# Both multi-head attentions of a four-layer gated model: ScalarE applies the norms, the share of the normed rows goes to the end of VectorE's tile

**Trace summary.** One profiled execution on the slowest core, in us unless ns is written; L12 is line 12 of the kernel. 1 busy time (PEld: TensorE's weight loads), 2 busy tenths in 40 slices (PEclk: granted clock), 3 DMA queues, 4 the chain that ended last, 5 costly groups with the idle time before them and its releaser, 6 DMA issues. The chain is left out here.

```text
span 1248.2 us, 26785 instructions
## 1 busy us (share of the span) xinstructions
PE 997.3 (80%) x8476; PEld 758.6 (61%) x8477; DVE 778.4 (62%) x1797; ACT 562.1 (45%) x1379; POOL 565.8 (45%) x717
## 2 busy tenths in 40 slices
PE   4887968887489999407999437889987969999997
PEld 3666857876357777407999413456555648887443
DVE  4576744445937998664555355355663737886876
ACT  2462323343137777343343145556651247885110
POOL 1373735566636767260000343466761237774200
PEclk9996989998779999658999758789998979997999
DMA  3363258864232111377776230000001000000000
GB/s 118 109 176 138 100 174 307 297 230 128 66 111 57 56 48 54 127 287 272 248 264 232 79 102 1 0 2 1 1 1 47 6 13 23 24 27 8 17 25 25
DMA packets 73531, 124.84 MB, mean 100 GB/s; under 512 B 15849, under 2 KB 44707, under 8 KB 73443
## 3 DMA queue, kind: packets, MB, share of 16 engines
q1 hardware_dynamic: 65859, 103.00, 24.9%
q0 software_dynamic: 7584, 20.72, 4.9%
HBM read 53.00 MB, written 24.64 MB: 62 GB/s over the span
## 5 line engine op out<-in xcount | busy, mean ns | idle before, releaser
L317 ACT ACTIVATE xnT<-bank 128x256 f32<-128x256 f32 (+1 forms) x112 | 41.5, 381 | 74.3 <-PE bank L306 73.3
L2974 POOL DMA_DIRECT2D l_results<-keep x23 | 12.5, 544 | 134.8 <-DVE keep L3077 134.8
L3349 PE MATMUL bank<-l_weights,room 128*128 x552 | 65.0, 273 | 3.8 <-DVE room L3377 2.3
L3337 PE MATMUL bank<-room,xnT 128*128 128x128 bf16 x1104 | 66.9, 221 | 0.0
L3337 PEld LDWEIGHTS bank<-room,xnT 128*128 128x128 bf16 x1104 | 65.1, 99 | 0.3
L1870 POOL TENSOR_TENSOR l2x_probs<-l2x_probs,l2x_inverse 128x333 f32<-128x333 f32 x64 | 49.1, 789 | 29.3 <-DVE l2x_inverse L1776 29.2
L2780 PE MATMUL bank<-room,l0r_placed 128*128 128x128 bf16 x936 | 59.8, 221 | 0.0
L3349 PEld LDWEIGHTS bank<-l_weights,room 128*128 128x128 bf16 x552 | 52.7, 98 | 11.8 <-issue 4.9
L2780 PEld LDWEIGHTS bank<-room,l0r_placed 128*128 128x128 bf16 x936 | 56.8, 99 | 0.5
L2565 PE MATMUL bank<-l0f_x_high,l_weights 128*128 128x256 bf16 x256 | 44.5, 296 | 12.4 <-PEq L2750 6.7
L1620 ACT ACTIVATE l2x_probs<-bank,l2x_neg_max 128x333 f32<-128x333 f32 x64 | 34.0, 536 | 43.5 <-DVE l2x_neg_max L1758 38.1
(11 more groups left out here) (446 smaller groups left out, 3123.9 us busy)
## 6 DMA issues: line engine op xcount, KB each, us to landing
xnT<-l_weights SPq DMA_DIRECT2D x23, 1024.0 KB, 5.2
l0r_placed<-l_weights SPq DMA_DIRECT2D x39, 512.0 KB, 3.4
l0w_staging<-in_L_ffn_weights SPq DMA_DIRECT2D x16, 480.0 KB, 3.5
l_weights<-in_L_ffn_weights SPq DMA_DIRECT2D x16, 384.0 KB, 3.1
room<-in_L_ffn_weights SPq DMA_DIRECT2D x12, 512.0 KB, 6.6
room<-l_rows SPq DMA_DIRECT2D x39, 128.0 KB, 3.2
l_results<-room POOLq DMA_DIRECT2D x39, 128.0 KB, 3.0
xnT<-in_L_ffn_weights SPq DMA_DIRECT2D x8, 512.0 KB, 7.8
```

The costliest lines, as they stand in the source:

```text
L317: act.activation(self.chip.xnT[:, :, span(t, P)], bank[:, 0:DIM].rearrange("p (k n) -> p k n", k=KD), ACT.Copy).then_inc(self.copied, 1)
L3337: last = pe.matmul(h_bank[u][:, m * P:(m + 1) * P], placed.parts[w][:, u, at:at + P], x[:, u, k, :], start=(s == 1), stop=(s == PARTS * KD))
L3349: last = pe.matmul(bank[:, 2 + u, 0:DIM], h[:, u, c * P:(c + 1) * P], expert_part(split[:, w, :, :], e, KD * hidden_width + c * DIM, DIM), ...
```

**Old kernel.**

- time, median of 3 runs: 1252.27 us (1249.81 to 1255.24)
- the profiled execution: own time, span of its trace: 1250.03 us, 1248.2 us
- busy over the span: TensorE, VectorE, ScalarE, GpSimd: 80%, 62%, 45%, 45%
- granted TensorE clock, mean: 0.893
- layer 1: `mixed` written by L1179, first and last of 16: 378.4 and 506.1 us
- layer 3: the same: 1028.0 and 1139.6 us

**Task.**

```python
def _layernorm(x, axis=-1, eps=1e-05):
    m = jnp.mean(x, axis=axis, keepdims=True)
    v = jnp.var(x, axis=axis, keepdims=True)
    return (x - m) / jnp.sqrt(v + eps)
...
x = x + jnp.tanh(g_xattn[1]) * _L1_xattn_ref(_layernorm(x, axis=-1), ctx_1024, ctx_1024, fside_BxS2_0, ...)
x = x + jnp.tanh(g_ffn[1]) * _L1_ffn_ref(_layernorm(x, axis=-1), ...)   # normalises its input once more; adds its input to its output
...
x = x + jnp.tanh(g_xattn[3]) * _L3_xattn_ref(_layernorm(x, axis=-1), ctx_1024, ...)
x = x + jnp.tanh(g_ffn[3]) * _L3_ffn_ref(_layernorm(x, axis=-1), ...)
```

**Change tried.** ScalarE computes the normed rows as `Identity(x * rstd + offset)`, with the offset `-mean * rstd` made by GpSimd in two more small operations per tile. In layer 1 both norms of a tile go that way, one before and one after ScalarE's exponentials; in layer 3 the only one goes before them. On VectorE the share of layer 1 is left, behind the tile's `normalise`. The other stages call the same class with `by_scalar=False` and are as before.

```diff
@@ -244,7 +244,7 @@
 
 
 
-    def __init__(self, st, banks, keep=None, keep_again=None, affine=None, share=None, depth=2):
+    def __init__(self, st, banks, keep=None, keep_again=None, affine=None, share=None, depth=2, by_scalar=False):
         self.chip, self.banks, self.depth = st.chip, banks, depth
         self.keep, self.keep_again, self.affine, self.share = keep, keep_again, affine, share
         self.xn = st.sb("xn", [P, depth, DIM])
@@ -260,6 +260,35 @@
             self.shifted, self.rstd = st.sb("both_shifted", [P, depth, 2]), st.sb("both_rstd", [P, depth, 2])
             self.main.rstd, self.twice.rstd = (self.rstd[:, :, n:n + 1].rearrange("p u a -> p (u a)") for n in range(2))
             self.twice.rstd_ready = self.main.rstd_ready
+        self.by_scalar = by_scalar
+        if by_scalar:
+            self.norms = [self.main] if self.twice is None else [self.main, self.twice]
+            if self.twice is None:
+                self.rstd = self.main.rstd[:, :].unsqueeze(2)
+            self.minus_mean = st.sb("minus_mean", [P, depth])
+            self.offset = st.sb("offset", [P, depth, len(self.norms)])
+            self.negated, self.offset_ready = st.sem("negated"), st.sem("offset_ready")
+
+    def make_offset(self, pool, t, u):
+        pool.tensor_tensor(self.minus_mean[:, u:u + 1], self.moments.mv[:, u, 0:1], self.main.constants[:, 5:6],
+                           ALU.mult).then_inc(self.negated, 1)
+        pool.wait_ge(self.main.rstd_ready, t + 1)
+        pool.wait_ge(self.negated, t + 1)
+        pool.tensor_tensor(self.offset[:, u, :], self.rstd[:, u, :],
+                           self.minus_mean[:, u:u + 1].to_broadcast([P, len(self.norms)]),
+                           ALU.mult).then_inc(self.offset_ready, 1)
+
+    def scalar_apply(self, act, t, u, n):
+        before = t - self.depth + 1
+        if n == 0:
+            wait(act, self.transposed, before)
+            if self.share is not None:
+                wait(act, self.shared, before)
+        act.wait_ge(self.x_updated, t + 1)
+        act.wait_ge(self.offset_ready, t + 1)
+        out = self.xn[:, u, :] if n == 0 else nth(self.keep_again, t)
+        act.activation(out, nth(self.chip.x, t), ACT.Identity, scale=self.rstd[:, u, n:n + 1],
+                       bias=self.offset[:, u, n:n + 1]).then_inc(self.norms[n].normed, 1)
 
     def vector_stats(self, dve, *tiles):
 
@@ -278,6 +307,9 @@
     def vector_apply_again(self, dve, t, u):
         if self.keep_again is not None:
             self.twice.apply(dve, t, u, nth(self.chip.x, t), nth(self.keep_again, t))
+        self.vector_share(dve, t, u)
+
+    def vector_share(self, dve, t, u):
         if self.share is not None:
             dve.wait_ge(self.main.normed, t + 1)
             dve.wait_ge(self.twice.normed, t + 1)
@@ -287,6 +319,8 @@
     def gpsimd(self, pool, t, u, n=1):
         if self.twice is None:
             self.main.power(pool, t, u, n)
+            if self.by_scalar:
+                self.make_offset(pool, t, u)
             return
         main, constants, shifted = self.main, self.main.constants, self.shifted[:, u, :]
         pool.wait_ge(self.moments.ready, t + 1)
@@ -466,7 +502,7 @@
 
         @block.vector
         def _(dve):
-            for n, value in enumerate((-0.5, LN_EPS, LN_EPS ** 2, 1.0, 1 + LN_EPS)):
+            for n, value in enumerate((-0.5, LN_EPS, LN_EPS ** 2, 1.0, 1 + LN_EPS, -1.0)):
                 dve.memset(chip.powers[:, n:n + 1], value).then_inc(powers_ready, 1)
 
             def arrived(g):
@@ -477,7 +513,7 @@
 
         @block.gpsimd
         def _(pool):
-            pool.wait_ge(powers_ready, 5)
+            pool.wait_ge(powers_ready, 6)
             pool.wait_ge(small_loaded, 48)
 
             tiles.gpsimd(pool)
@@ -878,7 +914,7 @@
         s_bank = [bank[:, 0, :], bank[:, 1, :]]
         p_bank = [bank[:, 2, :], bank[:, 3, :]]
         o_bank, q_bank, y_bank, n_bank = (bank[:, n, :] for n in (4, 5, 6, 7))
-        norm = NextNorm(st, [n_bank], **norm_args(st))
+        norm = NextNorm(st, [n_bank], by_scalar=True, **norm_args(st))
         clearing = Clearing(st, clear, 16) if clear is not None else None
         w, head_of, ctxT = given.w, given.head_of, chip.ctxT
         kT, qT = given.kT, given.qT
@@ -1117,8 +1153,12 @@
                             copy_scores(t + TPB, u, groups)
                         if half == 0 and not is_step(t, 0):
                             copy_mixedT(t - 1)
+                    if not is_step(b, 0):
+                        norm.scalar_apply(act, t - 2, u, 0)
                     if ahead >= 1 or u == 0:
                         exponents(t + 1, 1 - u)
+                    if not is_step(b, 0) and norm.twice is not None:
+                        norm.scalar_apply(act, t - 2, u, 1)
                     if u == 1 and ahead >= 2:
                         copy_q(b + 2)
                     feed.high(act, b, u)
@@ -1126,9 +1166,13 @@
                         norm.scalar(act, t - 2, u)
 
             batches(act, batch)
+            for n in range(len(norm.norms)):
+                norm.scalar_apply(act, TILES - 2, 0, n)
             copy_mixedT(TILES - 1)
-            for u in range(TPB):
-                norm.scalar(act, TILES - TPB + u, u)
+            norm.scalar(act, TILES - 2, 0)
+            for n in range(len(norm.norms)):
+                norm.scalar_apply(act, TILES - 1, 1, n)
+            norm.scalar(act, TILES - 1, 1)
 
         @block.vector
         def _(dve):
@@ -1199,19 +1243,16 @@
                             maxima(t + 1, 1 - u, half)
                         for g in (2 * half, 2 * half + 1):
                             low_probsT(t, g)
-                    if not is_step(b, 0):
-                        norm.vector_apply(dve, t - 2, u)
-                        norm.vector_apply_again(dve, t - 2, u)
                     if not is_step(t, 0):
                         update_x(t - 1, 1 - u)
                     normalise(t)
+                    if not is_step(b, 0):
+                        norm.vector_share(dve, t - 2, u)
 
             batches(dve, batch)
-            norm.vector_apply(dve, TILES - 2, 0)
-            norm.vector_apply_again(dve, TILES - 2, 0)
             update_x(TILES - 1, 1)
-            norm.vector_apply(dve, TILES - 1, 1)
-            norm.vector_apply_again(dve, TILES - 1, 1)
+            for u in range(TPB):
+                norm.vector_share(dve, TILES - TPB + u, u)
 
         @block.gpsimd
         def _(pool):
```

More of the change, by code:

```diff
@@ L98, in __init__ @@
         self.gate = sb("gate", [P, 8], F32)
-        self.powers = sb("powers", [P, 5], F32)
+        self.powers = sb("powers", [P, 6], F32)
         self.keep = sb("keep", [P, TILES, DIM], F32)
```

**Forecast.** The prediction took nearly full TensorE as the bound on any gain, with ScalarE's new passes on the loop feeding it. It summed 1252.3 + 2 + 2 + 0.6 to about 1256 us, range 1246 to 1266.

**After the run.** Run time stayed within half a per cent, up by 0.48%.

| | before | changed |
|---|---|---|
| median, 13 runs each | 1254.34 us | 1259.50 us |
| lowest to highest | 1249.81 to 1259.68 us | 1257.68 to 1263.68 us |
| the profiled execution, its span | 1250.03, 1248.2 us | 1259.18, 1257.5 us |

The ratio is 1.0048, with a 95% interval of 1.0032 to 1.0064: the changed kernel is about 6 us slower (5.2 us between the two medians).

What follows compares the result with a forecast made beforehand.

Steps and rivals of the forecast that it cites:

- the four terms: Layer 1's loop +2 us, layer 3's loop +2 us, and about +0.3 us at each of the two stage ends.
- +2 in layer 1's loop: Layer 1's attention: +0.1 to +0.4 us per pair of tiles, over seven pairs 1 to 3 us slower.
- TensorE nearly full, so little to gain: Both attentions: idle TensorE bounds any gain, at about 8.7 us in layer 1 and almost nothing in layer 3.
- In layer 1 one tile of a pair loses, the other wins: Layer 1's loop: an even tile loses about 0.6 us, an odd tile gets 0.2 to 0.7 us back.
- A norm pass of about 0.4 us on ScalarE: Both attentions: each norm pass moved to ScalarE takes about 0.4 us, by its 377 ns copy of the same size.
- Layer 3, one more pass against a full TensorE, +0.3 us a pair: Layer 3's loop: one 0.4 us ScalarE pass meets a full TensorE, about +0.3 us a pair, +2 us.
- The ends, +0.3 us each: Ends of both attention stages: the longer GpSimd chain adds about 0.3 us each.
- The rival, 1245 us by a freed VectorE: Layer 1: VectorE sets all tiles' pace; freeing it returns most of 8.7 us. Faster by over 0.5%: chance 0.2.

**Why the time came out inside the range, and which terms did not.**

**The cause.** The kernel became 6 us slower (ratio 1.0048, 1.0032 to 1.0064) for two reasons, both ScalarE's. At the end of layer 1 ScalarE's program has the norms of tile 14, which wait for GpSimd's offset, ahead of the last tile's copy that TensorE's output projection needs: the stretch from the last tile's `mixed` (the attention's output ahead of its projection) to the last logits behind the attention grew from 9.88 to 13.69 us. Turning the two around alone gave back 2.9 us there, and a ratio of 1.0010 (0.9989 to 1.0032) to the kernel before. In layer 3 the new pass takes time on a chain that was already full: its loop grew from 111.6 to 114.1 us and its end by 0.7 us; with VectorE doing layer 3's norm again the loop took 111.5 us. With both undone the ratio was 0.9998 (0.9979 to 1.0017), and layer 1's loop, where the change was kept, had 127.1 us against 127.7. So what is left of the change is worth nothing that can be measured.

**The direction and the total came out near, but of the four terms only layer 3's loop held.** The prediction said about 1256 us, from 1252.3 us of before, +2 in layer 1's loop, +2 in layer 3's and +0.3 at each end, which add to 1256.9. The traces have -0.6 and +2.5 us in the loops, +3.8 and +0.7 us at the ends. Two misses of opposite sign, 2.6 us too much in layer 1's loop and 3.5 too little at its end, left a total of +4.6 where 6.5 is seen. That the sum came so near is in part luck.

**TensorE nearly full, so little to gain: right as a bound.** In layer 1's window VectorE lost 22.7 of 114.25 us of work, and the loop gained 0.6 us; a pair of tiles in its middle took 17.1 to 17.6 us and takes 17.2 to 17.3. Of the 8.7 us that TensorE stood idle in 129 us, 7.6 are still there, so in layer 1 a full TensorE is not what kept the gain away; the steps below show ScalarE's passes in its place.

**In layer 1 one tile of a pair loses, the other wins: right in both directions, one size off.** The prediction had +0.6 us for what it calls the even tile and -0.2 to -0.7 us for the odd one. These are the intervals from the `mixed` of an even tile to the next, and from that of an odd tile to the next. In the middle of the loop the first went from 9.79 to 10.08 us, half of the forecast, the second from 7.78 to 7.14. So the net of a pair, forecast as +0.1 to +0.4 us, was -0.06 on the mean of the five middle pairs.

The prediction carried one pair over the whole loop, and so missed its two ends. The first pair went from 16.6 to 15.5 us (15.4 to 15.7 in every kernel with layer 1's norms on ScalarE). The last pair went from 16.2 to 18.0 us and the single interval behind it from 8.3 to 7.3, together 0.8 us more. In the last pair ScalarE waits 0.82 us for GpSimd's offset ahead of the exponentials. With passes of 8 columns it waited 1.30 us and the pair took 15.5, but the pair ahead of it took 1.0 us longer than in the changed kernel, so that run does not tell whether the wait is the reason. It stays open.

**A norm pass of about 0.4 us on ScalarE: mis-sized.** It was priced by a copy of the same size out of PSUM, 377 ns; it takes 590 ns, and 0.50 us of the chain where two instructions follow each other. The Trainium skill, "ScalarE: Activation LUTs", in its section "What ACT_TABLE_LOAD costs", gives 186 ns plus 0.833 ns a column with immediate operands, about 93 ns for each operand that is a column of 128 values, and an overlap of about 93 ns for instructions that follow each other. For 256 columns and two such operands that is an estimate of 585 ns, and 399 without them. The traces agree for the pass, with 590 ns and starts 0.50 us apart; the copy, with 377 ns, is somewhat shorter than the estimate.

**Layer 3, one more pass against a full TensorE, +0.3 us a pair: the mechanism right, the size short.** It was 0.45 us (15.04 to 15.5 us), nearly the pass's whole 0.50. The waits of the changed kernel in layer 3, 1050 to 1131 us (total us, times, longest), name the place:

```profile
PEld bank L1027 <- ACT l3x_probs L1120: 1.1, 3, 0.4
...
PE bank L1027 <- ACT l3x_probs L1120: 0.7, 3, 0.2
```

TensorE now waits for the exponentials before it transposes the next tile's probabilities; the waits of before list none such in the like window. The timeline shows that wait in every other tile, 0.38 to 0.46 us each time, here once in the changed kernel:

```profile
1081.77 0.87 PEld L1027 LDWEIGHTS bank<-ident,l3x_probs 128*77 128x77 f32 x8 [0.46 <-issue]
1081.78 1.09 PE L1027 MATMUL bank<-ident,l3x_probs 128*77 128x128 f32 x8 [0.22 <-ACT l3x_probs L1120]
```

The weight loads there put the wait down to the exponentials in three tiles and to "issue" in the other three. In the kernel before, the same loads (L991) wait for nothing at that place. The norm pass stands just ahead of the exponentials in ScalarE's program. In the other tile TensorE projects the queries meanwhile (1.89 us) and nothing is lost. With a second pass in each tile the interval with the wait grew from 8.88 to 9.38 us, with passes 0.21 us shorter it fell to 8.67, and the other stayed at 6.64 to 6.65 us in all three. A kernel with the pass behind the exponentials was not tried.

**The ends, +0.3 us each: the step that failed.** The prediction counted GpSimd's longer chain and not the order of ScalarE's program: the diff puts `scalar_apply(TILES - 2)` before `copy_mixedT(TILES - 1)`. In the kernel before, the copy starts 1.2 us after the last `mixed`, with the norm on another engine; in the changed one 3.9 us after, at 511.68 us, held by the offset, which GpSimd starts at 510.37 us, and by two passes. With the order turned round, 0.9 us of the 3.8 remains. The kernel before with GpSimd's two operations added had 0.6 us of it, so most of this rest is GpSimd's longer chain; that the rest of it is the longer pass is not shown. In layer 3 the same order costs 0.6 us (9.10 us against 8.54 with it turned round). There the offset is ready sooner (GpSimd's power takes 0.55 us on one column against 0.70 on two), and one pass stands ahead of the copy instead of two.

**The rival, 1245 us by a freed VectorE: fell.** VectorE was late by 1.5 us in every other tile of layer 1, and freeing it did take that away, but only 0.6 us came back there and 0.3 us was lost in the other tile, since the passes now stand on ScalarE, on the same chain. With both passes cut to 8 columns, 0.2 us less each, the longer interval of layer 1's middle went from 10.08 to 9.69 us, so ScalarE held all of it. The shorter one stayed at 7.13 us, though one more pass had made it 0.50 us longer: there something else is as late as ScalarE, and the runs do not say what.

**Not GpSimd.** With its two operations added to the kernel before, and VectorE made to wait for them, the ratio was 1.0038 (1.0020 to 1.0056), but its trace has that loss in layer 1 alone, on VectorE's own norm passes (a second pass of 852 ns where it was 403). Layer 3's loop had 111.4 us, as before. The trace accounts for 2.4 us of a measured 4.8, whose interval is 2.5 to 7.0; where the rest lies is not shown.

**What to carry to other kernels.**

Moving work from one engine to another is worth the old one's time only where the new one is off the chain. Here VectorE and ScalarE take turns on the same bank, so what one gave the other mostly took. Before you move an operation, write down what follows it in the new engine's program and what that waits for, at the loop's ends above all: an operation that waits for a late value holds back everything behind it. Price it by a row with the same kinds of operands, not the same size alone.

**What the runs showed of the hardware.**

A ScalarE pass with a per-row scale and offset takes 590 ns on 256 columns and 382 ns on 8, so it has a fixed part of some 375 ns, and each column adds 0.84 ns (both worked out from these two). The copy of 256 columns without them takes 377 ns.

In the two attentions a VectorE `tensor_scalar` of 128x256 took 0.40 us alone and up to 1.46 us beside a GpSimd operation; the share (L284, L316) 0.48 and up to 1.77 us. In the kernel before, without and with GpSimd beside it:

```profile
427.10 0.40 DVE L235 TENSOR_SCALAR keep<-x_res,l_weights  x1
...
433.94 1.22 POOL L1236 TENSOR_TENSOR l_weights<-l_weights 128x616 f32<-128x616 f32 x1
...
434.10 1.20 DVE L235 TENSOR_SCALAR l_weights<-x_res,l_weights 128x256 f32 x1
```

The Trainium skill, "GPSIMD Engine Reference", in its section "8. Key points", says that GpSimd shares its SBUF interfaces with VectorE and contends with instructions that have two SBUF inputs or run in a two-port mode; the traces agree, in that both of these operations get slower beside GpSimd. A VectorE operation that starts a little later can therefore cost twice as much: with two small GpSimd operations added ahead of it, the median of the second norm pass of layer 1 went from 403 to 852 ns.
